# First-layer expert weights: the low halves formed by VectorE in one fused operation

**Profile.** How to read it: one execution, slowest core, us unless ns; L and a number is a source line. 1 busy time by engine, 2 the same in 40 slices (tenths; PEclk the granted TensorE clock), 3 DMA queues, 4 the chain that set the end, 5 groups by cost and what they waited for, 6 DMA issues and landing times. The chain is left out here.

```text
span 1132.7 us, 29312 instructions
## 1 busy us (share of the span) xinstructions
PE 890.7 (79%) x7955; PEld 641.7 (57%) x7956; DVE 798.1 (70%) x2370; ACT 593.6 (52%) x1330; POOL 720.9 (64%) x952
## 2 busy tenths in 40 slices
PE   3588828888888888488888730589999999999972
PEld 1355516667677666345554430467677776777751
DVE  2577756888888888348687750687877777777983
ACT  1577723444444444366554510267666666667873
POOL 4688735666666666223777874646666666667695
PEclk9777767999999999589999965799999999999997
DMA  8921000000000000101221221312222222222682
GB/s 202 237 46 32 6 0 1 2 0 0 0 0 0 0 0 1 43 1 36 72 71 64 81 82 50 97 45 80 65 79 74 71 80 72 72 81 82 185 234 86
DMA packets 70812, 68.76 MB, mean 61 GB/s; under 512 B 11723, under 2 KB 66039, under 8 KB 70743
## 3 DMA queue, kind: packets, MB, share of 16 engines
q1 hardware_dynamic: 55514, 42.51, 14.5%
q0 software_dynamic: 12256, 25.22, 7.1%
q10 hardware_dynamic: 2972, 0.22, 0.2%
HBM read 39.53 MB, written 28.34 MB: 60 GB/s over the span
## 5 line engine op out<-in xcount | busy, mean ns | idle before, releaser
L1921 PE MATMUL bank<-W,exT 97*128 (+3 forms) x852 | 165.2, 329 | 0.3
L1934 PE MATMUL bank<-W,hT 128*128 (+1 forms) x1278 | 144.7, 248 | 14.5 <-issue 7.6
L1934 PEld LDWEIGHTS bank<-W,hT 128*128 128x128 f16 x1278 | 106.3, 97 | 59.2 <-issue 24.9
L898 POOL TENSOR_TENSOR rn<-ms,neghalf 128x24 f32<-128x24 f32 x32 | 133.4, 4168 | 3.4 <-POOL ms L895 1.4
L1844 POOL DMA_INDIRECT y_tok<-y,dest_i x110 | 117.6, 1069 | 21.6 <-issue 21.6
L2185 DVE BATCH_NORM_STATS2 est<-h 128x6 f32<-128x384 f32 x142 | 79.1, 557 | 65.7 <-ACT h L1984 64.9
L1293 POOL DMA_INDIRECT x_rows<-xp,slot_i x96 | 105.7, 1101 | 28.3 <-issue 28.3
L1984 ACT ACTIVATE h<-bank 128x384 f32<-128x384 f32 x142 | 69.5, 489 | 86.4 <-PE bank L1921 81.1
L1921 PEld LDWEIGHTS bank<-W,exT 97*128 97x128 f16 (+1 forms) x852 | 79.8, 98 | 39.8 <-issue 3.0
L1409 PE MATMUL bank<-xnT,w 96*128 96x512 f16 x384 | 95.3, 409 | 2.2 <-ACT xnT L1382 2.1
L1992 ACT ACTIVATE hT<-bank 128x384 f16<-128x384 f16 x142 | 69.5, 489 | 37.0 <-PE bank L1954 32.4
(11 more groups left out here) (324 smaller groups left out, 2090.0 us busy)
## 6 DMA issues: line engine op xcount, KB each, us to landing
xin<-x_rows SPq DMA_DIRECT2D x110, 98.0 KB, 1.9
x1buf<-y_tok SPq DMA_DIRECT2D x32, 288.0 KB, 3.8
W<-in_L_ffn_fc_w SPq DMA_DIRECT2D x28, 288.0 KB
x_rows<-xp SPq DMA_DIRECT2D x8, 384.0 KB, 3.0
xin<-x_rows SPq DMA_DIRECT2D x32, 96.0 KB, 2.9
out<-hbuf SPq DMA_DIRECT2D x32, 96.0 KB, 2.4
y_tok<-y,dest_i POOLq DMA_INDIRECT x110
x_rows<-xp,slot_i POOLq DMA_INDIRECT x96, 2.4
```

The lines of the kernel that those rows point to most:

```text
L898: pool.tensor_tensor(rn[:], ms[:], v.neghalf[:, 0:NQ], ALU.pow).then_inc(s.a_rn, 1)
L1921: mm = pe.matmul(HP[m][:, 0:FH], xT[0:rows, m, 2 * a + c, :], w[0:rows, b, c, :], start=(j == 0 and c == 0), stop=(j == 2 and c == 1))
L1934: mm = pe.matmul(YP[m][:, 0:D], hT[:, m, a, c * P:(c + 1) * P], w[:, b, c, :], start=(j == 0 and c == 0), stop=(j == 2 and c == FK - 1))
```

**Timings so far.**

- time, median of three runs: 1134.82 us
- profiled execution, its time / its span: 1134.38 us / 1132.7 us
- busy over the span: PE / DVE / ACT / POOL: 79% / 70% / 52% / 64%
- busy from 80 to 100 us: PE / DVE / ACT / POOL: 17.25 / 13.86 / 13.72 / 17.30 us of 20
- busy from 100 to 120 us: PE / DVE / ACT / POOL: 18.34 / 16.57 / 15.63 / 18.15 us of 20
- granted TensorE clock, 80 to 100 / 100 to 120 us: 0.81 / 0.68 of full speed
- GpSimd's subtractions (line 388), 28 of the 32: 25.8 us busy, 949 ns each
- ScalarE's scaling passes (line 462), 28 of the 32: 12.2 us busy, 507 ns each
- ScalarE's high halves (line 473), 28 of the 32: 12.5 us busy, 508 ns each

**Task.**

```python
h = h + attention(layernorm(h))
xf = layernorm(h).reshape(T, 192)
...
hid = jnp.einsum('td,edh->eth', xf, fc1_w) + fc1_b[:, None, :]
hid = gelu(hid); hid = (hid - mean) * rsqrt(var + 1e-5) * ln_w + ln_b
y = jnp.einsum('eth,ehd->etd', hid, fc2_w) + fc2_b[:, None, :]
out = jnp.einsum('te,etd->td', combine, y)
```

**Modification.** ScalarE no longer multiplies the raw weights by `WS` in place; it applies `WS` while it writes the high halves. The low halves, raw times `WS` less the high half, are formed by VectorE in one `scalar_tensor_tensor` for each of the four blocks of a step, placed after `centre` in its program order. GpSimd's subtractions and the semaphore between the two passes of ScalarE go. High and low halves hold the same values as before.

```diff
--- before.py
+++ after.py
@@ -292,7 +292,7 @@
                  "ids_clean", "id_turned", "col_turned", "seg_turned", "hot_ok", "tok_ok", "seg_ok", "cols_ok",
                  "early_ok", "wl_ok", "eye_ok", "diag_ok", "rope_ok", "chain",
                  "decay_in", "tanh_ok", "ln_ok", "df_in", "df_ok",
-                 "raw2_read", "w2_scaled", "col_sum", "centred", "w2_hi", "w2_lo", "w1_in", "w1_hi", "w1_lo", "b2_ok",
+                 "raw2_read", "w2_scaled", "col_sum", "centred", "w2_hi", "w2_lo", "w1_hi", "w1_lo", "b2_ok",
                  "tok0", "tok1", "seg_mm", "pos_add", "h_ok", "stats", "moments", "va_ok", "rs_ok",
                  "r2_ok", "m2_ok", "m2e_ok", "p2_ok", "x_ok", "xs_ok", "xT_mm", "xT_a", "xT_v", "lat_mm",
                  "lat_ok", "lat_hi", "lat_kept", "par_mm", "par_ok",
@@ -378,15 +378,6 @@
                     pool.tensor_tensor(diag[:, e % (2 * PER)], eye[:, e:e + 1, :].broadcast_to([P, FK, E]),
                                        lnb[:, e, :].rearrange("p (k o) -> p k o", o=1).broadcast_to([P, FK, E]),
                                        ALU.mult).then_inc(s.diag_ok, 1)
-
-            def first_lo(q):
-
-                for e in pair(q):
-                    pool.wait_ge(s.w1_hi, e + 1)
-                    for c in range(2):
-                        r = slice(0, HD + 1 - c)
-                        ins = pool.tensor_tensor(v.W1[r, e, 1, c, :], raw1(e, c), v.W1[r, e, 0, c, :], ALU.subtract)
-                    ins.then_inc(s.w1_lo, 1)
 
             def norm(i):
 
@@ -424,7 +415,6 @@
                     pool.wait_ge(s.h_ok, done(c, 2, 1))
                     gather(c + 2, c % 2)
                 diagonals(c + 2)
-                first_lo(c)
             pool.wait_ge(s.rope_ok, 4)
 
         @block.scalar
@@ -454,23 +444,15 @@
             act.wait_ge(s.df_in, 1)
             act.activation(df, df, ACT.Exp).then_inc(s.df_ok, 1)
 
-            def first_scaled(q):
+            def first_hi(q):
 
                 for e in pair(q):
                     wait_raw(act, e)
-                    for c in range(2):
-                        ins = act.activation(raw1(e, c), raw1(e, c), ACT.Copy, scale=WS)
-                    ins.then_inc(s.w1_in, 1)
-
-            def first_hi(q):
-
-                for e in pair(q):
-                    act.wait_ge(s.w1_in, e + 1)
                     if e >= PER:
                         act.wait_ge(s.w1_lo, e - PER + 1)
                     for c in range(2):
                         r = slice(0, HD + 1 - c)
-                        ins = act.activation(v.W1[r, e, 0, c, :], raw1(e, c), ACT.Copy)
+                        ins = act.activation(v.W1[r, e, 0, c, :], raw1(e, c), ACT.Copy, scale=WS)
                     ins.then_inc(s.w1_hi, 1)
 
             def second_scaled(q):
@@ -506,7 +488,6 @@
                         act.wait_ge(s.x_ok, done(i, G, b))
                         act.activation(xs[:, b, :], row(v.x1buf, i * G + b), ACT.Copy,
                                        scale=p2[:, b:b + 1]).then_inc(s.xs_ok, 1)
-                first_scaled(n)
                 second_scaled(n)
                 first_hi(n)
                 if tile(2):
@@ -703,6 +684,16 @@
                     dve.scalar_tensor_tensor(raw2(e), total, -1.0 / FH, raw2(e),
                                              ALU.mult, ALU.add).then_inc(s.centred, 1)
 
+            def first_lo(q):
+
+                for e in pair(q):
+                    dve.wait_ge(s.w1_hi, e + 1)
+                    for c in range(2):
+                        r = slice(0, HD + 1 - c)
+                        ins = dve.scalar_tensor_tensor(v.W1[r, e, 1, c, :], raw1(e, c), WS, v.W1[r, e, 0, c, :],
+                                                       ALU.mult, ALU.subtract)
+                    ins.then_inc(s.w1_lo, 1)
+
             def second_lo(q):
 
                 for e in pair(q):
@@ -750,6 +741,7 @@
                         dve.bn_aggr(mv[:, b, :], stat[:, b, :]).then_inc(s.moments, 1)
                 second_lo(n - 2)
                 centre(n - 1)
+                first_lo(n)
                 if n == 1:
                     fold_attention()
                 if tile(3):
```

**Estimate beforehand.** GpSimd's loop was taken to set the pace of the stage the change touches; gains of 3.5 + 1.2 + 1.2, some 5.9 us, with later stages unchanged, gave 1129.0 us, range 1123.5 to 1132.3 us.

**Outcome.** The kernel needs nearly the same time, 0.42% more.

The kernel after the change took 1141.61 us, the median of 19 runs (1134.98 to 1143.56); the kernel before took 1135.96 us beside it, the median of 19 runs (1132.42 to 1154.01). The ratio is 1.0042 with a 95% interval of 1.0027 to 1.0056: slower by about 0.4%, where 1129.0 us had been forecast, outside the range on the slow side. The profiled execution took 1139.55 us, its span is 1137.8 us, 5.1 us longer than before.

The account below looks back on a forecast made before the run.

Parts of the forecast that it names:

- The step that failed first: After the first turns of GpSimd's loop: the last steps of the first stage and all later stages keep their length.
- The gain in the first stage: First stage, GpSimd's loop without subtractions: 3.5 us at the first turns, about 1.2 in each of two more, some 5.9 us.
- The mechanism: First stage: GpSimd's loop, 13.82 us a turn, sets the pace; its subtractions, 3.52 us, lie on the path and go.
- VectorE's four fused operations: First stage, each step: VectorE takes on 2.2 us, against about 6 us in 20 that it has free.
- Its second-layer operations: First stage, VectorE: these should get shorter once GpSimd does not stream beside them; no size given.
- ScalarE's dropped scaling: First stage, ScalarE: off the path, but makes the first halves ready before VectorE asks for them; no size given.
- The slower way that was named: First stage, TensorE: low clock in five steps, 5 x 2.06 us lost against 5.9 won, 1139.2 us; slower: chance 0.05.

**Why the prediction was wrong.**

**The main cause.** The kernel became slower in stages that the change does not touch: the feed-forward stage went from 225.4 to 230.1 us and the opening of the experts from 55.4 to 58.6, with the same number of matmuls. Of these 7.9 us, 6.1 are longer matmuls (3.46 and 2.63 us), because TensorE ran more of them at the lower of its two granted clocks (1.2 and 2.4 GHz); the rest is longer waiting. In six feed-forward steps TensorE pauses for 2.6 to 3.4 us; some of these pauses are followed by a stretch at the low clock, in which 12 matmuls take 3.8 to 4.4 us instead of 2.75. This befell four of six pauses before and five of six after, and one group of 39 matmuls behind a shorter pause took 4.97 us instead of 3.38. With unused matmuls put into these pauses in both kernels, the feed-forward stage took 220.9 us in the unchanged and 221.2 us in the changed one, the opening 55.3 and 55.6, and the whole 1130.43 and 1129.64 us. The loss of 5.65 us no longer shows there, though the runs of the two (1128.5 to 1136.56 and 1128.47 to 1136.01) settle this to a few us only; in their profiles 3.2 us are left from the first attention matmul to the end (968.9 and 972.1).

**It was not what the change computes.** The kernel before, with nothing but 32 small clears added on VectorE in a stretch where it idles anyway, took 981.7 us from the first attention matmul to the end, as the changed kernel did, against 975.0 and 975.4 in two profiles of the kernel before. The change, too, adds 32 instructions to VectorE. In all five traces of kernels with 32 to 34 more of them, unchanged VectorE operations of the feed-forward stage take longer at the same place: in its first step four statistics take 1.29 us instead of 1.13 and four normalisations 2.64 or 2.65 instead of 2.38. In the three traces without them they never do. This is no shift in time, for the five enter the stage between 477.0 and 492.1 us and yet agree; and it is not the clock, for the pair with the filled pauses differs in the same way. In the kernels without the fill TensorE's first two pauses become 1.22 and 2.87 us by it, instead of 0.90 and 2.59. That these tenths of a us are what brings the additional low stretches is inferred: without the fill the stage took 230.1 to 231.2 us in the four kernels that have them, and 225.4 and 226.2 us in the two profiles that have not.

**The step that failed first** was that the last steps and all later stages keep their length. It was taken for granted, not read from the profile. From the first attention matmul to the end the changed kernel took 981.7 us instead of 975.0. Against a gain of a few us, four feed-forward pauses that already had slow matmuls behind them and two that had not were the larger account, and they were in the trace of the kernel before.

**The gain in the first stage was mis-sized**: 2.2 us instead of the 5.9 forecast (131.6 to 129.4; with the pauses filled 130.8 to 129.6). The mechanism was right as far as GpSimd goes. Its loop had set the pace, the four subtractions of a step (3.52 us) left it, and its last diagonals came 5.8 us earlier (107.61 instead of 113.42 us), with a head that was 0.6 us later, although it ran into new waits for VectorE's moments, of 2.17 us in one turn. What failed was that this lead would last to the end of the stage. Behind the last diagonals other work ends the waits: GpSimd itself waited 4.26 us for VectorE, and a group of column sums waited 2.33 us for VectorE and took 3.52 us instead of 2.12. So the lead was 4.06 us near the end of the stage. Another 2.5 us of it went in the tail, where two groups of matmuls took 5.69 us instead of 3.04 at the lower clock. The granted clock over that tail, 130 us to the end of the stage, was 0.63 after and 0.75 before.

**What was right.** VectorE's four fused operations took 1.96 us a step (2.2 estimated from a like one). Its second-layer operations fell from 2.82 to 1.39 us without GpSimd's stream beside them. ScalarE's dropped scaling cost nothing and gained nothing that the trace shows.

**The slower way that was named** was the right mechanism in the wrong place. It put the low clock into five steps of the first stage, for 1139.2 us. In the middle of that stage the clock in fact rose, from 0.68 to 0.86 between 100 and 120 us; it was the tail and the later stages that lost, and the time came out at 1141.61. That way was given far too small a chance. The Trainium skill, in "TensorE: Matmul & The Clock Gate", section "HAM oscillation — how this bites in real kernels", tells of a kernel that falls back to the slow clock at its waits and got faster with a loop order that keeps TensorE busy. The runs here agree as far as they go: filling the pauses took 6.5 us from the kernel before (1136.88 to 1130.43).

**What stays open.** Which pauses are followed by the low clock is not settled: in the changed kernel one of 2.90 us was not and one of 2.61 us was. Nor is it settled why VectorE's later operations lengthen with more instructions ahead of them, be it by their place or their number. Ending the first stage of the changed kernel 3.5 us later changed neither. Attention came out 2.7 us shorter (323.6 to 320.9), of which a second profile of the kernel before has 1.0 without any change. Also open are the 1.5 us by which the rest of the kernel grew (370.6 to 372.1). One tile in each turn of the experts' loop is longer in it: from VectorE's statistics of that tile to those of the next 3.11 us pass (median) in the changed kernel, with the pauses filled or not, and 2.95 to 3.01 us in all other kernels. But the changed kernel with two VectorE instructions more took 372.0 us there without that longer tile.

**What to carry to other kernels.**

Before a gain of half a per cent is forecast, look in all later stages for pauses of TensorE, and compare the same group of matmuls behind each of them: where it takes 2.75 us after some and 4.44 after others, that stage can move by several us with an edit upstream that computes nothing, and the forecast needs that as a term. Read an outcome of this size stage by stage from a mark that both traces have, and add something inert to the kernel before: if the inert edit costs the later stages as much as the change does, what the change computes is not the cause. Here filling the pauses with unused matmuls was worth more (6.5 us) than the change had been expected to bring.

**What the runs showed of the hardware beyond that.**

GpSimd's pass and VectorE's fused operations hinder each other where they overlap: four `scalar_tensor_tensor` of 97x384 took 5.08 and 4.40 us beside a GpSimd pass of the same size, and 1.95 us without; GpSimd's pass took 4.15 us there, and 4.58 us in a turn in which it met VectorE's second-layer operations; the kernel before's pass, with another first input, took 3.52 us. The kernel with both was the slowest of all, 1153.23 us. The Trainium skill states in "SBUF — State Buffer", section "Who interferes with whom", that a VectorE instruction with two inputs in SBUF contends with a GpSimd instruction that reads SBUF; the trace agrees, with the second layer's 2.82 us beside GpSimd and 1.39 us without as a second case.

Also unexpected: the last of the early loads on which ScalarE waits had landed between 26.1 and 29.7 us after the start. The changed kernel without and with the filling matmuls, which come only in later stages, had 26.7 and 29.7 us: 3 us of difference between two profiles that is not the work of an edit to that stage.
